# The last stage of a four-part transformer block: rounded rows turned as lower half words, residuals and rounding dealt out anew

## What was changed

The rounding constant grows by 0x4300, so the lower 16 bits of a rounded fp32 value hold 0x4300 plus the whole number. TensorE turns only these lower halves, read as bf16 with a stride of two, into bf16 words of PSUM; ScalarE reads those as 16-bit integers and takes 0x4300 off. The turned gated row so fills one bank of PSUM instead of two. GpSimd rounds columns 512 to 1023 of each gated row, ScalarE columns 0 to 511. Every residual goes over ScalarE (scaling from PSUM) and GpSimd (addition); VectorE's share of them is gone. The scales of the normalised rows are worked out in five groups of batches instead of two. At the change of stages ScalarE loads the SiLU table and takes the squares of batch 14 at other places, and VectorE adds the last attention residual behind `step4(-1)`.

```diff
+SHIFT = float(0x4300)
+I16 = mybir.dt.int16
...
-        z_zd, z_sc, z_resd = counted("z_zd"), counted("z_sc"), counted("z_resd")
+        z_zd, z_sc = counted("z_zd"), counted("z_sc")
...
-        z_hq, z_hT, z_hTs, z_d, z_res = (counted(n) for n in ("z_hq", "z_hT", "z_hTs", "z_d", "z_res"))
+        z_hq, z_hT, z_hTs, z_d, z_res, z_hq2 = (counted(n) for n in ("z_hq", "z_hT", "z_hTs", "z_d", "z_res", "z_hq2"))
...
         stored = [sem("stored0"), sem("stored1")]
-        xq_bank, g_banks, u_banks, hT_banks, d_bank = bank[0], banks[:, 3:5, :], banks[:, 5:7, :], banks[:, 1:3, :], bank[7]
+        xq_bank, g_banks, u_banks, hT_bank, d_bank = bank[0], banks[:, 3:5, :], banks[:, 5:7, :], bank[1], bank[7]
+        HP = 512
+
+
+
+        def lower(row, j):
+            return row[:, j * P:(j + 1) * P].bitcast(BF16).rearrange("p (c two) -> p c two", two=2)[:, :, 0]
+
+        def shifted(bank_, n):
+            return bank_[:, :].bitcast(I16)[:, 0:n].rearrange("p (k n) -> p k n", n=P)
...
-        def chunks(bank2):
-            return bank2.rearrange("p h (k n) -> p (h k) n", n=P)
         p4.close()
...
                 def store(b, half_, before):
-                    sp.wait_ge(z_res, nth(b + 1))
-                    sp.wait_ge(z_resd, nth(b + 1))
+                    sp.wait_ge(z_res, nth(b * TB + TB))
                     sp.sem_inc(sp_goes, 1)
...
-                groups = (0, NB // 2)
+                groups = (0, NB // 2, NB - 6, NB - 4, NB - 2)
...
                         batch_normalise(pool, b + 3)
-                    if last(b0, k, 4):
-                        row_scales(0)
+                    for g in range(3):
+                        if last(b0, k, 4 - g):
+                            row_scales(g)
                 loop3(pool, step3)
...
                 def step4(i):
-                    if i == 4:
-                        row_scales(1)
+                    if i == 3:
+                        row_scales(3)
+                    if i == 8:
+                        row_scales(4)
                     n = i + 3
...
                         pool.sem_inc(pool_goes, 1)
-                        pool.tensor_scalar(zxn[:, n % 4, :], zxn[:, n % 4, :], of_x(zsc2, n), ROUND, ALU.mult, ALU.add).then_inc(z_xq, 1)
+                        pool.tensor_scalar(zxn[:, n % 4, :], zxn[:, n % 4, :], of_x(zsc2, n), ROUND + SHIFT, ALU.mult, ALU.add).then_inc(z_xq, 1)
+                    if tile(i):
+                        pool.wait_ge(z_sc, nth(i + 4))
+                        pool.sem_inc(pool_goes, 1)
+                        pool.tensor_scalar(zh[:, i % 3, HP:FF], zh[:, i % 3, HP:FF], of_h(zsc2, i), ROUND + SHIFT, ALU.mult, ALU.add).then_inc(z_hq2, 1)
+                    if tile(n):
                         pool.wait_ge(z_h2, nth(n - 2))
...
                     n = i - 4
-                    if tile(n) and n % 2 == 0:
-                        pool.wait_ge(z_zd, nth(n // 2 + 1))
+                    if tile(n):
+                        pool.wait_ge(z_zd, nth(n + 1))
                         pool.sem_inc(pool_goes, 1)
-                        pool.tensor_tensor(x_all[:, n, :], x_all[:, n, :], zd[:, n // 2 % 2, :], ALU.add).then_inc(z_res, 1)
+                        pool.tensor_tensor(x_all[:, n, :], x_all[:, n, :], zd[:, n % 2, :], ALU.add).then_inc(z_res, 1)
                     n = i + 5
...
                         pool.wait_ge(z_dq, nth(n + 4))
-                        pool.wait_ge((z_zd, z_resd)[n % 2], nth(n // 2 - 1))
+                        pool.wait_ge(z_zd, nth(n - 3))
                         pool.sem_inc(pool_goes, 1)
                         pool.tensor_scalar(zrd[:, n % 4:n % 4 + 1], of_h(zdq2, n), dmean[:, 0:1], 1.0, ALU.mult, ALU.mult).then_inc(z_rd, 1)
-                pool.memset(rnd[:, :], ROUND).then_inc(t_rnd, 1)
+                pool.memset(rnd[:, :], ROUND + SHIFT).then_inc(t_rnd, 1)
                 loop4(step4, -5)
...
                         act.wait_ge(z_u, nth(n - 1))
-                        act.activation(zxT[:, n % 2, :, :], xq_bank[:, 0:D].rearrange("p (k n) -> p k n", k=KD), ACT.Copy,
-                                       bias=-ROUND).then_inc(z_xTs, 1)
+                        act.activation(zxT[:, n % 2, :, :], shifted(xq_bank, D), ACT.Copy, bias=-SHIFT).then_inc(z_xTs, 1)
                     n = i + 1
...
                         act.wait_ge(z_d, nth(n - 1))
-                        act.activation(zhT[:, n % 2, :, :], chunks(hT_banks), ACT.Copy, bias=-ROUND).then_inc(z_hTs, 1)
+                        act.activation(zhT[:, n % 2, :, :], shifted(hT_bank, FF), ACT.Copy, bias=-SHIFT).then_inc(z_hTs, 1)
                     n = i
...
                         act.wait_ge(z_sc, nth(n + 4))
-                        act.activation(zh[:, n % 3, :], zh[:, n % 3, :], ACT.Identity, scale=of_h(zsc2, n), bias=rnd[:, 0:1]).then_inc(z_hq, 1)
+                        act.activation(zh[:, n % 3, 0:HP], zh[:, n % 3, 0:HP], ACT.Identity, scale=of_h(zsc2, n), bias=rnd[:, 0:1]).then_inc(z_hq, 1)
                     n = i - 3
-                    if tile(n) and n % 2 == 0:
+                    if tile(n):
                         act.wait_ge(z_rd, nth(n + 1))
                         act.wait_ge(z_d, nth(n + 1))
-                        act.wait_ge(z_res, nth(n // 2 - 1))
-                        act.activation(zd[:, n // 2 % 2, :], d_bank[:, 0:D], ACT.Identity, scale=zrd[:, n % 4:n % 4 + 1]).then_inc(z_zd, 1)
-                    if i == 1:
-                        row_squares(NB - 1)
+                        act.wait_ge(z_res, nth(n - 1))
+                        act.activation(zd[:, n % 2, :], d_bank[:, 0:D], ACT.Identity, scale=zrd[:, n % 4:n % 4 + 1]).then_inc(z_zd, 1)
+                    if i in (-1, 1):
+                        row_squares(NB - 2 + (i + 1) // 2)
...
                         act.activation(apT[:, :, :], halves(pT_b), ACT.Copy).then_inc(a_pTs, 1)
+                    if last(b0, k, 1):
+                        act.activation(warm[:, :], gates[:, 0:1], ACT.Silu)
+                        act.wait_ge(t_rnd, 1)
                     if last(b0, k, 3):
...
                         half_weight(1)
-                    if inside(b0, k, NB) and b >= 1:
+                    if inside(b0, k, NB - 1) and b >= 1:
                         row_squares(b - 1)
...
                         values3(b + 1)
-                    if last(b0, k, 2):
-                        act.activation(warm[:, :], gates[:, 0:1], ACT.Silu)
-                        act.wait_ge(t_rnd, 1)
                 loop3(act, step3)
...
                                                  scalar=zdeq[:, n % 3, 1:2], in1=zg[:, :, :], op0=ALU.mult, op1=ALU.mult).then_inc(z_h2, 1)
-                    n = i - 3
-                    if tile(n) and n % 2 == 1:
-                        dve.wait_ge(z_rd, nth(n + 1))
-                        dve.wait_ge(z_d, nth(n + 1))
-                        dve.scalar_tensor_tensor(out=x_all[:, n, :], in0=d_bank[:, 0:D], scalar=zrd[:, n % 4:n % 4 + 1],
-                                                 in1=x_all[:, n, :], op0=ALU.mult, op1=ALU.add).then_inc(z_resd, 1)
                     n = i + 1
...
                             dve.wait_ge(z_hq, nth(i))
+                            dve.wait_ge(z_hq2, nth(i))
                         dve.tensor_scalar(zdq2[:, i % 2, cols], zmax2[:, cols], CLIP, 1.0 / QMAX, ALU.max, ALU.mult).then_inc(z_dq, 1)
...
                         dve.reciprocal(zsc2[:, i % 2, cols], zdq2[:, i % 2, cols]).then_inc(z_sc, 1)
+
+                def residual3(b):
+                    dve.wait_ge(m_bias, nth(b))
+                    dve.wait_ge(a_o, nth(TB * b))
+                    dve.wait_ge(a_inv, nth(b))
+                    for t in range(TB):
+                        dve.scalar_tensor_tensor(out=x_all[:, (b - 1) * TB + t, :], in0=o_b[:, t * D:(t + 1) * D], scalar=ainv[:, t:t + 1],
+                                                 in1=x_all[:, (b - 1) * TB + t, :], op0=ALU.mult, op1=ALU.add,
+                                                 accum_out=zsum[:, (b - 1) * TB + t:(b - 1) * TB + t + 1]).then_inc(a_res, 1)
...
                         batch_stats(dve, b + 3)
-                    if inside(b0, k - 1, NB):
-                        dve.wait_ge(m_bias, nth(b))
-                        dve.wait_ge(a_o, nth(TB * b))
-                        dve.wait_ge(a_inv, nth(b))
-                        for t in range(TB):
-                            dve.scalar_tensor_tensor(out=x_all[:, (b - 1) * TB + t, :], in0=o_b[:, t * D:(t + 1) * D], scalar=ainv[:, t:t + 1],
-                                                     in1=x_all[:, (b - 1) * TB + t, :], op0=ALU.mult, op1=ALU.add,
-                                                     accum_out=zsum[:, (b - 1) * TB + t:(b - 1) * TB + t + 1]).then_inc(a_res, 1)
+                    if inside(b0, k - 1, NB - 1):
+                        residual3(b)
                     if inside(b0, k, NB):
...
                 loop3(dve, step3)
```

(11 more changed lines are left out.)

## What the kernel has to compute

```
x = x + tanh(g_xattn[0]) * cross_attention(layernorm(x), ctx, ...)      # 16 heads, L0
x = x + tanh(g_ffn[0])   * ffn(layernorm(x), ...)                       # gelu, low rank
x = x + tanh(g_xattn[1]) * cross_attention(layernorm(x), ctx, ...)      # one head, L1
x = x + tanh(g_ffn[1])   * gated_ffn(layernorm(x), w_gate, w_up, w_down)

def _act_quant(x):                       # per row, to whole numbers from -128 to 127
    scale = 127.0 / clip(max(abs(x), axis=-1), 1e-5)
    return clip(round(x * scale), -128.0, 127.0) / scale
def _bitlinear(x, w):                    # _weight_quant: -1, 0 or 1 times the mean magnitude
    return einsum('bsi,oi->bso', _act_quant(x), _weight_quant(w))
def gated_ffn(x, w_gate, w_up, w_down):  # x is 16 x 256 x 256, the inner width is 1024
    gate, up = silu(_bitlinear(x, w_gate)), _bitlinear(x, w_up)
    return _bitlinear(gate * up, w_down)
```

## Baseline

| | us |
|---|---|
| median of 3 runs (lowest, highest) | 860.91 (860.38, 861.25) |
| the profiled execution, its time | 861.35 |
| the profiled execution, its span | 859.6 |
| busy in the span: TensorE, its weight loads | 838.4 (98%), 712.1 (83%) |
| busy in the span: ScalarE, VectorE, GpSimd | 657.3 (76%), 581.4 (68%), 451.4 (53%) |
| busy in the 20 us from 776 to 796 us: TensorE, ScalarE, VectorE, GpSimd | 19.84, 19.49, 17.73, 12.16 |

### One profiled run, no edit

The page is one execution under the profiler, slowest core; times in us unless marked ns, Lnnn a source line. Parts: engine busy times, 40 slices in busy tenths (PEclk is TensorE's granted clock), DMA queues, the critical chain, the costliest instruction groups (busy, mean ns, idle before and its releaser), DMA issues.

```text
span 859.6 us, 22513 instructions
## 1 busy us (share of the span) xinstructions
PE 838.4 (98%) x6864; PEld 712.1 (83%) x6879; DVE 581.4 (68%) x2143; ACT 657.3 (76%) x1866; POOL 451.4 (53%) x888
## 2 busy tenths in 40 slices
PE   7999999999999999999999999999999999799997
PEld 7888889888998899888988887666799988477775
DVE  4665666666666666566666767664677775888884
ACT  4877887778777787778777867756466667899996
POOL 3655355555545535545555553344477774566652
PEclk9999999999999999999999999999999999999999
DMA  7510110011011011011003020000122220011111
GB/s 214 137 51 2 49 49 18 31 49 49 0 49 49 0 49 49 0 49 49 24 0 124 5 96 2 1 1 1 41 78 76 74 61 20 2 38 38 39 38 50
DMA packets 31687, 37.53 MB, mean 44 GB/s; under 512 B 6032, under 2 KB 22544, under 8 KB 31632
## 3 DMA queue, kind: packets, MB, share of 16 engines
q1 hardware_dynamic: 31344, 36.85, 13.3%
q10 hardware_dynamic: 288, 0.00, 0.0%
HBM read 24.26 MB, written 12.58 MB: 43 GB/s over the span
## 4 chain that ended last, share of the span: by engine, by line
PE 89%; DVE 4%; ACT 3%; issue 2%; DMA 1%; POOL 0%; SPq 0%; DVEq 0%; POOLq 0%; ACTq 0%
PE banks L1324 11%; PE banks L1351 11%; PE banks L1366 11%; PE banks L1304 10%; PE banks L1337 10%; PE banks L1543 5%; PE banks L1600 5%; PE banks L1416 3%; PE banks L1641 3%; PE banks L1628 3%; PE banks L1698 2%; PE banks L1532 2%; PE banks L1243 2%; PE banks L1270 2%; PE banks L1403 2%
## 5 line engine op out<-in xcount | busy, mean ns | idle before, releaser
L550 POOL TENSOR_SCALAR probs<-probs,rowinv 128x128 f32<-128x128 f32 x256 | 97.3, 380 | 157.8 <-DVE rowinv L977 156.5
L734 ACT ACTIVATE probs<-probs,negmax 128x256 f32<-128x256 f32 x256 | 127.8, 499 | 0.0
L551 POOL TENSOR_SCALAR probs<-probs,rowinv 128x256 f32<-128x256 f32 x256 | 124.1, 485 | 0.0
L971 DVE CUSTOM_DVE_ANT_0 probs<-banks,mask 128x256 f32<-128x256 f32 x256 | 107.4, 419 | 0.0
L1337 PE MATMUL banks<-ident,probs 128*128 128x128 f32 x768 | 106.4, 274 | 0.8 <-DVE probsT L981 0.8
L732 ACT ACTIVATE probs<-probs,negmax 128x128 f32<-128x128 f32 x256 | 100.8, 394 | 2.6 <-DVE negmax L971 2.6
L977 DVE RECIPROCAL rowinv<-rowsum 128x4 f32<-128x4 f32 x128 | 22.4, 175 | 118.8 <-ACT probs L734 118.7
L1324 PE MATMUL banks<-k_sb,q_sb 64*128 64x256 f32 (+1 forms) x1024 | 101.0, 337 | 1.4 <-ACT v_sb L718 1.0
L1324 PEld LDWEIGHTS banks<-k_sb,q_sb 64*128 64x128 f32 x1024 | 85.2, 187 | 16.1 <-issue 11.8
L1351 PE MATMUL banks<-probsT,v_sb 128*64 128x256 f32 (+1 forms) x1024 | 97.3, 332 | 0.0
L1337 PEld LDWEIGHTS banks<-ident,probs 128*128 128x128 f32 x768 | 87.2, 141 | 3.1 <-POOL probs L551 2.2
(11 more groups left out here) (241 smaller groups left out, 2347.6 us busy)
## 6 DMA issues: line engine op xcount, KB each, us to landing
x_all<-in_x_dram SPq DMA_DIRECT2D x16, 256.0 KB, 3.0
ctx_sb<-in_ctx_dram SPq DMA_DIRECT2D x16, 256.0 KB, 3.1
ctx_turned_high<-cTH SPq DMA_DIRECT2D x16, 256.0 KB, 2.0
ctx_turned_low<-cTL SPq DMA_DIRECT2D x16, 256.0 KB, 2.2
acH<-ctx_turned_high SPq DMA_DIRECT2D x16, 256.0 KB, 2.6
acL<-ctx_turned_low SPq DMA_DIRECT2D x16, 256.0 KB, 2.9
out_dram<-x_all SPq DMA_DIRECT2D x16, 256.0 KB, 2.1
raw<-in_L_xattn_W_q_dram SPq DMA_DIRECT2D x2, 512.0 KB, 5.2
```

Source lines behind the costliest of these rows:

```text
L550: pool.tensor_scalar(probs[:, r, 0:P], probs[:, r, 0:P], rowinv[:, r, 0:1], 1.0, ALU.mult, ALU.mult)
L551: pool.tensor_scalar(probs[:, r, P:BLK], probs[:, r, P:BLK], rowinv[:, r, 1:2], 1.0, ALU.mult, ALU.mult).then_inc(norm_done, 1)
L734: act.activation(probs[:, r, P:BLK], probs[:, r, P:BLK], ACT.Exp, bias=negmax[:, r, 1:2], scale=-1.0, accum_out=rowsum[:, r, 1:2]).then_in ...
L971: dve.tensor_tensor_reduce(probs[:, r, P:BLK], second, mask[:, :], -1.0, -MASKED * 10, ALU.add, ALU.min, negmax[:, r, 1:2]).then_inc(max_d ...
```

## A guess before measuring

TensorE bounds the kernel before at 3.70 us per tile; afterwards GpSimd and VectorE were to give 3.53 us. The sum 860.9 - 4 - 1.5 = 855.4 us was taken as 855.8 us, between 852.5 and 860 us.

## On the chip

The edit saved 0.52% of the run time.

The changed kernel takes 856.09 us (median of 5 runs, 856.00 to 856.41) against 860.8 us for the kernel before (median of 5 runs beside them, 859.83 to 861.25): a ratio of 0.9948, 95% interval 0.9933 to 0.9963. The span of the profiled execution fell from 859.6 to 854.3 us. The time is almost the forecast one. It did not come from where the forecast had put it.

What follows compares the result with a forecast made beforehand.

Steps and rivals of the forecast that it cites:

- 4 us in the even steps: Even part of the last stage: 3.53 us per tile expected, 0.17 us saved on about 24 tiles, 4 us.
- 1.5 us at the head: Stage's head: first gated row no longer waits for the last attention residual, sixteen-column root cut up; about 1.5 us back.
- TensorE bounds the even steps, and the turns shorten it: Even last stage: TensorE sets 3.70 us per tile; half-word transposes save about 0.55 us, leaving TensorE 3.15 us.
- GpSimd's step of about 3.5 us: Even last stage: added residual (0.37 us) and rounding (about 0.70 us) raise GpSimd's step from 2.56 to about 3.5 us.
- 3.43 us stays VectorE's floor: Even last stage: VectorE, unheld by TensorE and rid of its residuals, repeats every 3.43 us.
- its way to lose: Even last stage: VectorE's traffic slows GpSimd's longer passes to a 3.9 us step, about 866 us; chance of slower 0.11.
- fall below VectorE's 3.43 us: Even last stage: ScalarE gives up half its rounding, gains half a residual per tile, and falls below 3.43 us.
- as the forecast had feared: Stage's head: two of the small roots cut from the sixteen-column root fall on a full GpSimd; no separate size given.
- The tail is about even: End of the stage: shorter rounding and turning against GpSimd's addition behind the last product; about even, no gain counted.

## Afterwards

### Why the time was right and its parts were not

The forecast was 855.8 us and 856.09 us was measured. Of its three terms (4 us in the even steps, 1.5 us at the head, nothing at the end) the traces show 0.87, 1.81 and 1.98 us. That the sum came out is luck: the 3.1 us missing in the even steps were in good part made up by the last three tiles, which the forecast had put at nothing.

**Main cause.** The gain of 4.7 us comes from two parts of the change, and the third works against them. Half-word turns alone, put into the kernel before, took 856.94 us against 860.6 us: 3.7 us gained. The new order of the stage's head alone took 858.55 us: 2.05 us gained. Both together, with rounding and residuals dealt out as before, took 854.84 us: 5.8 us, their sum. The new dealing of rounding and residuals then costs 1.25 us. What makes it a loss is one instruction of two columns: with that freed of GpSimd, the whole change took 853.29 us, 1.55 us less than without the dealing.

**TensorE bounds the even steps, and the turns shorten it: right.** Before, a step took 3.70 us and the chain of waits stayed on TensorE. After, the chain is VectorE's, and the eight turns of a gated row fell from 1.04 to 0.61 us of busy time.

**GpSimd's step of about 3.5 us: right.** GpSimd's half of the rounding took 0.69 us (0.70 expected). With VectorE's scale instruction freed of GpSimd, the step was 3.49 us and the chain of waits ran over GpSimd; 3.53 us had been forecast for it.

**"3.43 us stays VectorE's floor": the step that failed.** The forecast let VectorE, rid of its residuals, repeat every 3.43 us and GpSimd set the step at 3.53 us. VectorE's own instructions do take 3.43 us a step while GpSimd has idle time. But once GpSimd is busy nearly all the time, the instruction that makes scales out of two row maxima meets a row pass of GpSimd. It took 0.39 us instead of 0.17 us, in all even steps but one, and ended within 0.03 us of the end of that pass; in the one where it came too late to be held, the step was 3.42 us. GpSimd in turn starts its next step from those scales. So the two engines' work is strung together in a loop: from GpSimd's first pass at 795.92 us to the end of its last row pass at 799.14 us, with which the scale instruction ends, then VectorE's reciprocal (0.17 us from 799.20), then the next first pass at 799.56 us: 3.64 us. Moving residuals off VectorE took 0.13 us from its step (3.56 to 3.43 us); this wait put 0.21 us back. With the maxima written to PSUM, and otherwise only one wait at the stage's start added, the instruction took 0.16 us in the middle of GpSimd's pass, the step 3.49 us and the kernel 853.29 us. The forecast had named a slowing of GpSimd's passes by VectorE as its way to lose; the hold went the other way, and cost 2.8 us.

The Trainium skill, page "SBUF — State Buffer", section "Who interferes with whom", says that VectorE and GpSimd share a pair of SBUF ports as an exclusive lock for a whole instruction, that `tensor_scalar` can take it, and that a VectorE instruction with at most one SBUF input outside the two-port modes does not contend. Beside GpSimd's row passes the traces agree: 0.39 us with the SBUF source, 0.16 us with the PSUM source beside the same pass. Beside its root, the power that makes scales out of row variances, they do not: in the kernel before the instruction took 0.17 us, with the SBUF source, inside a root of 2.91 us. No run here shows the lock itself.

**4 us in the even steps: mis-sized.** Forecast was 0.17 us on each of some 24 tiles; 18 even steps gave 0.87 us. With the scale instruction freed they gave 3.27 us, 0.18 us each: the hold is what the term lacked. Without the new dealing they gave 1.94 us, at 3.56 us a step, where VectorE still has its residuals and sets the step. ScalarE, which was to fall below VectorE's 3.43 us, gained little: half of the rounding still took 0.82 us of 1.26 us, and it was busy for 19.08 of 20 us.

**1.5 us at the head: nearly right.** The lead meant here is how much sooner VectorE starts a tile's gated row than in the kernel before, less the 0.64 us by which that execution was behind before the stage. It was 1.53 us by tile 5. Some 1.1 us of that is the new order, where VectorE's first gated row no longer stands behind the last attention residual (the order alone had 1.1 us by tile 5); 0.4 us came at tile 3, where before VectorE had waited 0.29 us for ScalarE's SiLU. 1.05 us more came at tile 6, where before a root of sixteen columns had held up GpSimd for 2.91 us, and 0.06 us by tile 9. Then GpSimd's root of four columns, for the last two batches, took 0.83 us back, since it fell on a full GpSimd, as the forecast had feared; with rounding and residuals dealt as before, the same root cost nothing. That leaves 1.81 us.

**"The tail is about even": right for the tail, and blind to the steps ahead of it.** From the start of the last gated row to the end of the span it was 13.12 us before and after. But the last three tiles, in which no new rows are normalised, gained 1.98 us. Before, they still went at TensorE's 3.48 to 3.69 us a step; after, at 2.87 to 3.13 us, since VectorE, which now sets the step, has no new row's maximum to find there. Half-word turns alone gave 1.31 us of it, as did the change without its new dealing; the other 0.67 us is the dealing's.

### What to carry to other kernels

When work is moved onto an idle engine, its idle time may have been what let a neighbour's small instructions through. Check which of the neighbour's instructions on the critical path will now always meet a busy engine, and look for a duration that doubles while its size has not changed. Split a change of several parts before judging it: here two parts gave 5.8 us and the third took 1.25 us back, which the total hides. And sum up the first and last steps of a pipeline by themselves: here 2.0 of 4.7 us lay in the last three tiles of 32. When two traces are laid side by side, look first how far apart they are ahead of the change: here 0.64 us were, which would have passed for a gain.

### What the runs showed of the hardware that was not expected

A VectorE `tensor_scalar` of 128x2 fp32 with source and destination in SBUF took 0.17 us beside an idle GpSimd and 0.36 to 0.45 us when it met a row pass of GpSimd, ending with that pass, but 0.17, 0.17 and 0.20 us in the three cases in which it began 0.07 to 0.10 us before a pass ended. With a PSUM source it took 0.16 us beside the same pass. It was not held by GpSimd's root, the power that makes scales out of row variances (first two lines, kernel before), and with one column it was not held by an addition pass (last two lines), the kind of pass that held two columns for 0.45 us:

```profile
748.71 2.91 POOL L650 TENSOR_TENSOR zrstd<-zvar,half 128x16 f32<-128x16 f32 x1
749.09 0.17 DVE L1195 TENSOR_SCALAR zdq<-zmax 128x2 f32<-128x2 f32 x1 [0.30 <-DVE zmax L1183]
...
845.19 0.73 POOL L678 TENSOR_TENSOR x_all<-x_all,zd 128x256 f32<-128x256 f32 x1 [2.40 <-ACT zd L905]
845.57 0.15 DVE L1195 TENSOR_SCALAR zdq<-zmax 128x1 f32<-128x1 f32 x1
```

Whether two instructions of one column would have avoided the hold was not run. VectorE's reductions of 1024 SBUF columns and its products of a PSUM and an SBUF row showed no such hold beside GpSimd (1.21 to 1.23 and 1.27 to 1.28 us throughout). ScalarE's rounding of 512 columns took 0.82 us against 1.26 us for 1024, so half the columns saved only a third of its time.
